# Cross-attention on one core: the first eight units of probabilities take the way through DRAM

### Which function is being tuned?

```python
a = layer_norm(ctx, gamma, beta)              # ctx: 8 x 64 x 1024
Q = heads(x @ Wq.T)                           # x: 8 x 1024 x 1024, 16 heads of 64
K, V = heads(a @ Wk.T), heads(a @ Wv.T)
attn = softmax(Q @ K^T / 8, over the 64 keys) # the mask is all ones in the data
out = x + tanh(gate) * (merge(attn @ V) @ Wo.T)
```

### What was edited?

Units 0 to 7 are turned by VectorE and pass through DRAM as units 16 and up do (their softmax starts 11 slots ahead of the split instead of 9); GpSimd makes their remainder, and their values product alternates between banks 6 and 7. TensorE transposes only units 8 to 15. ScalarE rounds V five slots ahead where VectorE makes its remainder three slots ahead; before, both were three ahead. The load of first_x comes one step later and waits for the stores of p_turned. In the prologue GpSimd's second weight remainder waits for VectorE's first context remainder.

```diff
--- before.py
+++ after.py
@@ -44,8 +44,10 @@
     s_scr = nc.dram_tensor("s_scratch", [rows, D], F32, kind="Internal").ap()
     v_scr = nc.dram_tensor("v_scratch", [B * S, D], F32, kind="Internal").ap()
     wo_scr = nc.dram_tensor("wo_split_scratch", [7, P, 2, HC, HD], F32, kind="Internal").ap()
-    ON_PE = 16
-    p_scr = nc.dram_tensor("p_scratch", [8 * ROUNDS - ON_PE, P, 4, P], F32, kind="Internal").ap()
+
+    PE_FROM, PE_TO = 8, 16
+    ON_PE = range(PE_FROM, PE_TO)
+    p_scr = nc.dram_tensor("p_scratch", [8 * ROUNDS - len(ON_PE), P, 4, P], F32, kind="Internal").ap()
 
     with ExitStack() as ctx:
         ARENA = 218
@@ -337,7 +339,7 @@
 
         UNITS = 8 * ROUNDS
         MAX, EXP, SUM, TURN, FETCH = 0, 2, 4, 6, 9
-        AHEAD_PE, AHEAD = 9, 12
+        AHEAD_FIRST, AHEAD_PE, AHEAD = 11, 9, 12
 
         def values_at(u):
             return 56 * (ROUNDS + u // 8 - 1) + 7 * (u % 8) - 9
@@ -350,16 +352,16 @@
 
         SOFT = []
         for u in range(UNITS):
-            SOFT.append(split_slot(u) - (AHEAD_PE if u < ON_PE else AHEAD))
+            SOFT.append(split_slot(u) - (AHEAD_PE if u in ON_PE else AHEAD_FIRST if u < PE_FROM else AHEAD))
             if u > 0:
                 SOFT[u] = max(SOFT[u], SOFT[u - 1] + 1)
 
         def soft_slot(u):
             return SOFT[u]
 
-        def v_split(z):
-
-            return [(b, four) for b in range(B) for four in range(2) if values_at(16 * b + 4 * four) // 4 - 3 == z]
+        def v_split(z, ahead):
+
+            return [(b, four) for b in range(B) for four in range(2) if values_at(16 * b + 4 * four) // 4 - ahead == z]
 
         def units(when, now):
             return [u for u in range(UNITS) if when(u) == now]
@@ -367,20 +369,27 @@
         def prob(u):
             return probs[:, u % PROBS, :]
 
+        def moved(u):
+
+            return u if u < PE_FROM else u - len(ON_PE)
+
+        def unit_moved(v):
+            return v if v < PE_FROM else v + len(ON_PE)
+
         def by_key(u):
-            if u < ON_PE:
+            if u in ON_PE:
                 return banks[:, 6, :]
-            i = (u - ON_PE) % BY_KEY
+            i = moved(u) % BY_KEY
             return p_by_key[:, i - 1, :] if i else p_by_key0[:]
 
         def o_bank(u):
-            return banks[:, 7 if u < ON_PE or u % 2 else 6, :]
+            return banks[:, 7 if u in ON_PE or u % 2 else 6, :]
 
         def wait_by_key(eng, u):
-            if u < ON_PE:
-                eng.wait_ge(p_transposed, u + 1)
+            if u in ON_PE:
+                eng.wait_ge(p_transposed, u - PE_FROM + 1)
             else:
-                eng.wait_ge(p_in[(u - ON_PE) % BY_KEY], 16 * ((u - ON_PE) // BY_KEY + 1))
+                eng.wait_ge(p_in[moved(u) % BY_KEY], 16 * (moved(u) // BY_KEY + 1))
 
         block = ctx.enter_context(nc.Block())
 
@@ -462,10 +471,10 @@
                 if u == 0:
                     for i in range(3):
                         sp.wait_ge(wo_split_stored[i], 16 * ((WO_PIECES + 2 - i) // 3))
-                elif u >= PROBS + ON_PE:
-                    sp.wait_ge(turned, u - PROBS - ON_PE + 1)
+                elif u >= PROBS and u - PROBS in ON_PE:
+                    sp.wait_ge(p_transposed, u - PROBS - PE_FROM + 1)
                 elif u >= PROBS:
-                    sp.wait_ge(p_transposed, u - PROBS + 1)
+                    sp.wait_ge(turned, moved(u - PROBS) + 1)
                 if j == 0:
                     for q in range(4):
                         sp.wait_ge(q_stored[q], 16 * (u // 8 + 1))
@@ -473,7 +482,7 @@
                 sp.dma_start(prob(u).rearrange("p (t n) -> p t n", t=4), src).then_inc(s_in[u % PROBS], 16)
 
             def store_p(u):
-                v = u - ON_PE
+                v = moved(u)
                 sp.wait_ge(turned, v + 1)
                 to = p_scr[v].rearrange("(h k) i n -> k h i n", h=4)
                 for i in range(4):
@@ -481,13 +490,13 @@
                         "k (h n) -> k h n", h=4)).then_inc(p_stored[v % TURNED], 16)
 
             def fetch_p(u):
-                v = u - ON_PE
+                v = moved(u)
                 if v == 0:
                     sp.wait_ge(mask_made, ROUNDS)
                 elif v == 1:
                     sp.wait_ge(b_lo_made, 14 * B)
                 elif v >= BY_KEY:
-                    sp.wait_ge(p_lo_made, u - BY_KEY + 1)
+                    sp.wait_ge(p_lo_made, unit_moved(v - BY_KEY) + 1)
                 sp.wait_ge(p_stored[v % TURNED], 64 * (v // TURNED + 1))
                 sp.dma_start(by_key(u), p_scr[v].rearrange("p i n -> p (i n)")).then_inc(p_in[v % BY_KEY], 16)
 
@@ -505,6 +514,8 @@
                 sp.dma_start(c_out[:, q], quad_rows(x, n, q)).then_inc(q_in[q], 16)
 
             def load_first_x():
+                for i in range(2):
+                    sp.wait_ge(p_stored[i], 64 * ((PE_FROM - 1 - i) // TURNED + 1))
                 sp.dma_start(first_x[:], quad_rows(x, ROUNDS, 0)).then_inc(q_in[0], 16)
 
             def after_product(n, k):
@@ -538,7 +549,7 @@
                 s, g = z // 2, z % 2
                 n, k = s // 7, s % 7
                 for u in units(soft_slot, z - FETCH):
-                    if u >= ON_PE:
+                    if u not in ON_PE:
                         fetch_p(u)
                 if g == 0 and s > 0:
                     after_product((s - 1) // 7, (s - 1) % 7)
@@ -574,12 +585,12 @@
                             if q == 13:
                                 sp.wait_ge(b_lo_made, 14 * rnd + 14)
                                 load_b(2, rnd + 1, 1, 1)
-                if n + 1 == ROUNDS and k == P6 and g == 0:
+                if n + 1 == ROUNDS and k == P3 and g == 0:
                     load_first_x()
                 if n + 1 == ROUNDS and k == P4 and g == 0:
                     load_quad(ROUNDS, 3)
                 for u in units(soft_slot, z - TURN):
-                    if ON_PE <= u < ON_PE + 4:
+                    if PE_TO <= u < PE_TO + 4:
                         store_p(u)
                 for u in units(soft_slot, z + 3):
                     load_s(u)
@@ -604,7 +615,7 @@
                         sp.wait_ge(o_done, u + 1)
                         load_v(m // 2 + 1, j // 4)
                 for u in units(soft_slot, z - TURN):
-                    if u >= ON_PE + 4:
+                    if u < PE_FROM or u >= PE_TO + 4:
                         store_p(u)
 
             for z in range(2 * STEPS):
@@ -635,6 +646,8 @@
             for w in range(ITEMS):
                 hi, lo = w_ring[:, w % 8, 0, :], w_ring[:, w % 8, 1, :]
                 pool.wait_ge(w_hi_made, w + 1)
+                if w == 1:
+                    pool.wait_ge(ctx_lo_made, 1)
                 nc.gpsimd.tensor_tensor(lo, raw_item(w), hi.bitcast(F32), ALU.subtract).then_inc(w_lo_made, 1)
 
             def sum_a(n, k):
@@ -662,8 +675,8 @@
 
             def split_p_lo(u):
                 pool.wait_ge(p_hi_made, u + 1)
-                if u == ON_PE:
-                    pool.wait_ge(p_lo_made, ON_PE)
+                if u == PE_TO:
+                    pool.wait_ge(p_lo_made, PE_TO)
                 nc.gpsimd.tensor_tensor(p_parts[:, u % 2, 1, :], by_key(u), p_parts[:, u % 2, 0, :].bitcast(F32),
                                         ALU.subtract).then_inc(p_lo_made, 1)
 
@@ -892,7 +905,7 @@
                         copy_o(u)
                     for u in units(soft_slot, z - EXP):
                         exponential(u)
-                    for b, four in v_split(z):
+                    for b, four in v_split(z, 5):
                         split_v_hi(b, four)
 
         @block.vector
@@ -1119,6 +1132,8 @@
 
             def split_p_lo(u):
                 dve.wait_ge(p_hi_made, u + 1)
+                if u == PE_FROM:
+                    dve.wait_ge(p_lo_made, PE_FROM)
                 nc.vector.tensor_tensor(p_parts[:, u % 2, 1, :], banks[:, 6, :], p_parts[:, u % 2, 0, :].bitcast(F32),
                                         ALU.subtract).then_inc(p_lo_made, 1)
 
@@ -1172,14 +1187,14 @@
                     for u in units(soft_slot, z - SUM):
                         sum_rows(u)
                     for u in units(split_slot, z):
-                        if u < ON_PE:
+                        if u in ON_PE:
                             split_p_lo(u)
                     for u in units(soft_slot, z - TURN):
-                        if u >= ON_PE:
+                        if u not in ON_PE:
                             turn_blocks(u)
                     for u in units(soft_slot, z - MAX):
                         row_max(u)
-                    for b, four in v_split(z):
+                    for b, four in v_split(z, 3):
                         split_v_lo(b, four)
             for g in range(2):
                 add_last(g)
@@ -1264,7 +1279,9 @@
 
             def transpose_p(u):
                 pe.wait_ge(probs_done, u + 1)
-                wait(pe, p_lo_made, u)
+                pe.wait_ge(p_lo_made, u)
```

(4 more changed lines are left out.)

### What does the profiler show before the change?

The page is one execution under the profiler, slowest core; times in us unless marked ns, Lnnn a source line. Parts: engine busy times, 40 slices in busy tenths (PEclk is TensorE's granted clock), DMA queues, the critical chain, the costliest instruction groups (busy, mean ns, idle before and its releaser), DMA issues.

```text
span 1507.4 us, 20192 instructions
## 1 busy us (share of the span) xinstructions
PE 1471.2 (98%) x6624; PEld 1196.4 (79%) x6624; DVE 1174.3 (78%) x1373; ACT 907.5 (60%) x1926; POOL 534.1 (35%) x364
## 2 busy tenths in 40 slices
PE   6999999999999999999999999999999999999999
PEld 5666888888888888888787787887878878787887
DVE  6445888787878787878866888888888889888743
ACT  4556655454545454546776777677767767677521
POOL 5344000000000000000223776666766657776640
PEclk9999999999999999999999999999999999999999
DMA  7699756666565656556399888787878777788632
GB/s 279 221 380 392 265 189 213 199 218 208 195 217 187 224 183 223 188 194 201 116 303 321 257 262 258 224 227 227 241 238 255 226 229 234 226 259 247 202 122 84
DMA packets 294952, 344.32 MB, mean 228 GB/s; under 512 B 27456, under 2 KB 168896, under 8 KB 294848
## 3 DMA queue, kind: packets, MB, share of 16 engines
q1 hardware_dynamic: 279616, 328.35, 67.9%
q10 hardware_dynamic: 15232, 14.68, 2.8%
HBM read 196.16 MB, written 143.65 MB: 225 GB/s over the span
## 4 chain that ended last, share of the span: by engine, by line
PE 90%; DVE 3%; issue 2%; ACT 2%; DMA 2%; SPq 1%; POOL 0%; DVEq 0%; ACTq 0%
PE banks L1202 29%; PE banks L1203 28%; PE banks L1204 28%; PE banks L1231 3%; ACT probs L822 1%; SPq L480 1%; DVE c_out L1078 1%; DVE a_ring L983 1%; DMA probs<-s_scratch 1%; DMA c_out<-x 0%; PE banks L1270 0%; DMA out<-c_out 0%; PE banks L1196 0%; ACT v_diag L837 0%; DMA ctx_n<-ctx_x 0%
## 5 line engine op out<-in xcount | busy, mean ns | idle before, releaser
L1202 PE MATMUL banks<-parts,a_ring 128*128 128x512 f32 x1792 | 700.9, 391 | 15.1 <-DVE a_ring L983 15.0
L1204 PE MATMUL banks<-parts,a_ring 128*128 128x512 f32 x1792 | 698.7, 390 | 0.0
L1203 PE MATMUL banks<-parts,a_ring 128*128 128x512 f32 x1792 | 698.6, 390 | 0.0
L1202 PEld LDWEIGHTS banks<-parts,a_ring 128*128 128x128 f32 x1792 | 336.9, 188 | 88.5 <-DVE a_ring L983 18.9
L1204 PEld LDWEIGHTS banks<-parts,a_ring 128*128 128x128 f32 x1792 | 337.1, 188 | 70.6
L1203 PEld LDWEIGHTS banks<-parts,a_ring 128*128 128x128 f32 x1792 | 337.0, 188 | 69.3
L752 ACT CAST a_ring<-a_sum 128x1024 fp32r<-128x1024 f32 x128 | 134.4, 1050 | 228.7 <-PE banks L1204 203.0
L983 DVE TENSOR_TENSOR a_ring<-a_sum,a_ring 128x1024 fp32r<-128x1024 f32 x128 | 212.2, 1658 | 74.3 <-ACT a_ring L752 74.3
L1078 DVE TENSOR_TENSOR c_out<-banks,c_out 128x1024 f32<-128x1024 f32 x158 | 191.9, 1214 | 91.5 <-PE banks L1204 90.8
L822 ACT ACTIVATE probs<-probs,neg_max 128x64 f32<-128x64 f32 x1024 | 258.7, 337 | 5.4 <-DVE neg_max L1092 5.4
L661 POOL TENSOR_TENSOR probs<-probs,row_rec 128x512 f32<-128x512 f32 x128 | 134.9, 1055 | 256.7 <-DVE row_rec L1101 256.7
(11 more groups left out here) (78 smaller groups left out, 1383.9 us busy)
## 6 DMA issues: line engine op xcount, KB each, us to landing
xq<-x_t SPq DMA_DIRECT2D x32, 1024.0 KB, 5.8
s_scratch<-c_out SPq DMA_DIRECT2D x64, 512.0 KB, 3.1
probs<-s_scratch SPq DMA_DIRECT2D x128, 256.0 KB, 4.2
c_out<-x SPq DMA_DIRECT2D x63, 512.0 KB, 5.4
out<-c_out SPq DMA_DIRECT2D x63, 512.0 KB, 4.2
b_raw<-m_scratch SPq DMA_DIRECT2D x29, 1024.0 KB, 6.7
m_scratch<-m_stage SPq DMA_DIRECT2D x16, 1792.0 KB, 13.5
p_scratch<-p_turned SPq DMA_DIRECT2D x448, 64.0 KB, 2.5
```

What stands on the lines that cost most here:

```text
L1202: pe.matmul(to, wl, mh, start=first, stop=False, skip_group_check=joined)
L1203: pe.matmul(to, wh, ml, start=False, stop=False, skip_group_check=joined)
L1204: return pe.matmul(to, wh, mh, start=False, stop=last, skip_group_check=joined)
```

### How long did it take before?

| what | value |
|---|---|
| time, median of 3 | 1510.53 us (1507.29 to 1510.87) |
| profiled execution | 1509.14 us, span 1507.4 us |
| TensorE (PE) busy | 1471.2 us, 98% of the span |
| VectorE (DVE) / ScalarE (ACT) / GpSimd (POOL) busy | 1174.3 / 907.5 / 534.1 us |
| 720 to 740 us: PE, DVE, POOL busy, DMA share | 18.33, 18.96, 4.84 us, 0.37 |
| 740 to 760 us: the same | 20.00, 14.40, 3.57 us, 0.69 |
| 780 to 800 us: the same | 20.00, 11.05, 8.88 us, 1.01 |
| VectorE's block turn L1109 / its remainder of a unit L1122, 700 to 860 us | 685 / 653 ns |
| GpSimd's remainder of a unit L667, 700 to 860 us | 1612 ns |
| VectorE's remainder of 1,024 elements L989 | 1221 ns |

### What was expected?

The prediction took TensorE to bound the kernel at about 700 to 800 us. Its terms, -3.5 - 1.0 - 0.8 + 0.8 = -4.5 us, gave 1506.0 us, range 1502.5 to 1509.8.

### Did it help?

Faster: a run takes 1.0% less time than it did.

The changed kernel takes 1494.34 us (median of 4; 1493.49 to 1494.96) against 1510.51 us before (median of 4): ratio 0.9897, 95% interval 0.988 to 0.9914.

A forecast was written before the change was run, and what follows sets the result against it.

The forecast's parts named there:

- The transposes: 3.5 us off TensorE: At 700 to 800 us, the first eight units no longer need four transposes each on TensorE: 8 x 0.44 = 3.5 us less.
- The 0.8 us charged for all that is added: Cost of VectorE's earlier turns and softmax, GpSimd's extra 8 x 1.6 us, and stores and fetches through DRAM: 0.8 us.
- The forecast's worry: At 700 to 740 us, VectorE work and GpSimd interference delay a_ring remainders, stalling TensorE over 8 us: about 1514 us; slower 0.11.
- The stall of 1.67 us on the first units' remainder: At 720 to 740 us, TensorE's transposes waited for VectorE's remainder; GpSimd now makes it, giving about 1 us back.
- The start: 0.8 us forecast: At the start, VectorE's first context remainder falls from 1.50 to about 0.65 us without GpSimd beside it, giving 0.8 us.

### Why was the prediction wrong?

**What the gain was.** The forecast was 4.5 us, 16.2 us were measured, and the main cause is V's spacing: ScalarE rounds V, VectorE makes V's remainder from it, and the change puts the rounding two slots further ahead. The forecast's sum had no term for this part of the change and gave no reason for leaving it out; that is the step that failed. With only ScalarE's rounding of V moved from three to five slots ahead the kernel took 1496.38 us against 1510.49 us; with that and the small wait in the prologue undone and the rest of the change kept it took 1515.80 us. In the kernel before, VectorE reached V's remainder while ScalarE was still in a row of exponentials (2.02 us) ahead of the rounding. It stood up to 2.20 us, then its two remainders took 3.82 us instead of 0.87 us, and the add into c_out and the a_ring remainder behind them, an operand of TensorE's next product, came late. TensorE stood 2.08 us, once per new batch item of V, six times after 900 us. Matched operation by operation, the changed kernel gains 17.5 us on the kernel before at these places: six times 2.4 us, and 1.6 us more in each of two of the six, where the granted clock of the kernel before fell to 0.59 and 0.63, near the lower of its two levels (1.2 of 2.4 GHz), for about four microseconds after the gap.

The Trainium skill, page "PSUM — Partial Sum Buffer", section "Engine vs sequencer instructions", calls the queues of ScalarE and VectorE strict first-in, first-out; the trace agrees, as the add at 1028.90 us started only after the V remainders ahead of it.

The slow remainders lay beside a GpSimd a_sum of 2.42 us: one V remainder alone takes 0.37 to 0.42 us, the slowest of the kernel before 2.39 us, the slowest after 1.41 us. The Trainium skill, page "SBUF — State Buffer", section "Who interferes with whom", says that a VectorE instruction with two SBUF inputs contends with a GpSimd instruction that reads SBUF; the trace agrees with these numbers. In the changed kernel the c_out add, which takes one of its inputs from PSUM, kept its 1.23 us beside such an a_sum, and the a_ring remainder behind it took 2.17 us instead of 1.22 us. So rounding earlier takes the wait away and mostly moves the interference. In the one place read closely, the time from the start of the wait to the end of the a_ring remainder fell from 8.4 to 5.7 us; 2.2 us of this is the wait, the rest is the interference. No run separates the two.

**Where it could have been read.** The profile before had it: TensorE's costliest group of matmuls waited 15.0 us in all for VectorE's a_ring remainder, TensorE's busy time was 273.77 of 280 us from 1200 us on, and VectorE waited for ScalarE's rounding of V 14 times, 20.1 us in all. The forecast looked only at 700 to 800 us; between 700 and 860 us there were two waits of that kind, 1.7 us together. An operation that runs once per batch item recurs through the whole second half, and the whole was not asked.

**The transposes: 3.5 us off TensorE.** Right as a removal (32 instructions fewer), wrong as a gain. With the first eight units through DRAM and V's spacing and the prologue wait undone, the time was 0.3% longer than before the change (ratio 1.0028, 1.0016 to 1.0041). In the changed kernel TensorE's gaps between 700 and 860 us are 11.2 us, in the kernel before 7.5 us, and a stretch of granted clock 0.69 was added: together with 3.5 us fewer of transposes it ends 2.85 us slower there. The 0.8 us charged for all that is added was the second step that failed: 2.85 us slower in spite of 3.5 us taken off makes about 6.4 us.

**What the charge should have held.** The forecast's worry was VectorE's amount of work and GpSimd beside it. The two large gaps of the changed kernel between 700 and 780 us (3.40 and 2.35 us) had another origin, late transfers. The softmax begins two slots earlier, and the scores of one unit landed 11.6 us after their issue, behind loads of x and of the next matrix and beside those of V; VectorE stood 4.38 us for them, and TensorE 3.40 us. With the scores of the first seven units loaded two slots earlier the gap became 0.75 us and 3.0 us came back (1491.91 us). And the fetch of the last of the eight units took 8.6 us among the loads of Wo's parts; ScalarE copied values late, and TensorE's first transposes of the second eight waited 2.35 us for that copy out of the PSUM bank. With Wo's parts loaded three slots later this gap was gone and the slowest fetch took 4.5 us, but TensorE then stood 7.9 of the 20 us from 820 to 840 us, and the kernel took 1499.19 us, more than the 1494.34 us of the change. The forecast took the transfer engines at 0.37 busy from one stretch (720 to 740 us); the stretch that mattered, 760 to 780 us, was at 0.85 before and at 1.03 after, and the forecast's own table had 1.01 for 780 to 800 us.

**The stall of 1.67 us on the first units' remainder, of which 1 us was to come back.** That wait itself vanished, since GpSimd makes the remainder, but TensorE now waited 3.40 us and then 1.04 and 1.30 us for VectorE there. Between 720 and 740 us it was busy 15.46 of 20 us, against 18.33 us before, so no gain shows.

**The start: 0.8 us forecast, 0.3 us measured.** VectorE's first context remainder fell from 1.50 to 0.67 us, as estimated (0.65 us). TensorE's 26 context transposes on the chain took 5.33 us instead of 4.63 us, though, which ate most of it. That is not the change's doing as far as the profiles show: in five kernels without the new wait, the kernel before among them, they took 4.62 to 5.58 us, in three with it 5.19 to 5.58 us. In one of the five, behind transposes of 5.58 us, the remainder took 0.67 us too, so the new wait may not be needed for that. Why the transposes vary is open.

The direction was right by luck: the parts of the change that the forecast priced cost time on the whole, and the part that it left out carried the gain.

### What carries over to other kernels?

When two engines hand work to each other in fixed order, put the first half at least one slot ahead of the second: the wait costs the whole queue behind it, and one slot was worth as much as two here (1495.39 and 1496.38 us); moving the second half later instead gained nothing (1514.70 us). Before pricing an edit, ask for TensorE's waits over the whole run and find every recurrence of the line that is edited, also where the busy share says 98%. Work taken off TensorE that goes through DRAM is paid where its loads and fetches meet a stretch of full transfer engines; look at that stretch, and issue the loads earlier first.

### What did the hardware show that was not expected?

- Equal gaps of TensorE do not cost the same. Of six gaps of 2.08 us in the kernel before, four cost 2.4 us and two 4.0 us; only behind the two did the granted clock fall, to 0.59 in one stretch of four microseconds. A gap of 3.40 us in the kernel after was followed by none, but the same gap of 3.42 us was followed by a fall, to 0.62 and to 0.50 over four microseconds, in two other kernels: the one with only the way through DRAM and the one with Wo's parts loaded later.
- The four gaps without a fall of the clock cost about 0.3 us more than their idle time (2.4 us for 2.08 us).
- Unchanged code before 700 us ran 2.6 to 3.75 us longer in the four kernels profiled together than in the kernel before, and 0.10 and 0.51 us longer in the two profiled later; the loss lies between 100 and 165 us, where the transfer engines were at 0.95 to 1.06. Why is open. The profiled execution is one of the timed ones, so differences of two or three microseconds between kernels are told here by the starts of matched operations, not by the medians.
